# Loads of the last stage issued inside the edge loop, and the tiles laid out anew

### What is the reference?

```python
# x: (16, 1024, 256); adj: (1024, 1024), used as A_a and A_m; all float32
pre_u = einsum('bud,dk->buk', h_t, W1[:d])
pre_v = einsum('bvd,dk->bvk', h_t, W1[d:])
hidden = relu(pre_u[:, :, None, :] + pre_v[:, None, :, :] + b1)
S = sigmoid(einsum('buvk,ko->buvo', hidden, W2)[..., 0] + b2[0])
a_t = einsum('buv,bud->bvd', S * A_a, h_t)
m_t = einsum('uv,bud->bvd', A_m, h_t) * h_t
z_t = beta1*h_t + beta2*(einsum('bvd,de->bve', a_t, Wa) + ba) + beta3*(einsum('bvd,de->bve', m_t, Wm) + bm)
```

### What does the change do?

`first_u` and `first_v` move to the bottom of the freed memory and are taken over by hWa tiles 1 and 2; the tables that only the set-up uses come next and are taken over by the third gate tile `masked2`. SyncE issues the load of hWa 1 at block `n_blk - 4`, of hWa 2 and raw 2 at `n_blk - 3`, of hWa 3 at `n_blk - 1`, of hWa 4 and raw 3 after the last block's matmuls, all ahead of its wait for the scatters. hWa 5 to 7 stay where they were. GpSimd no longer waits for the scatters. The base of z for vt = 0 is loaded by ScalarE's queue at t = 1 and not at t = 5.

```diff
--- before
+++ after
+        rows_scope = ctx.enter_context(ExitStack())
+        first_u = sb("first_u", [P, ROW], fp32r, scope=rows_scope)
+        first_v = sb("first_v", [P, ROW], fp32r, scope=rows_scope)
         work = ctx.enter_context(ExitStack())
+
         ident = sb("ident", [P, P], scope=work)
         ones = sb("ones", [1, P], scope=work)
-        group_sign = sb("group_sign", [P, EG], scope=work)
-        mixed_sign = sb("mixed_sign", [P, GW], scope=work)
-        own_sign = sb("own_sign", [P, NG], scope=work)
         slot_row = sb("slot_row", [P, SLOTS], scope=work)
         slot_next = sb("slot_next", [P, SLOTS], scope=work)
-        idx_all = sb("idx_all", [P, TILES, NBLK], i32, scope=work)
-        left_u = sb("left_u", [P, LEFT], i32, scope=work)
...
         restart = sb("restart", [P, N], scope=work)
         above = sb("above", [P, P], scope=work)
         above_half = sb("above_half", [P, P], scope=work)
         row_weight = sb("row_weight", [P, 2], fp32r, scope=work)
...
         left_base = sb("left_base", [P, LEFT], scope=work)
+        left_tmp = sb("left_tmp", [P, 3, LEFT], scope=work)
         ones_col = sb("ones_col", [P, 1], scope=work)
+        own_sign = sb("own_sign", [P, NG], scope=work)
+
+        group_sign = sb("group_sign", [P, EG], scope=work)
+        mixed_sign = sb("mixed_sign", [P, GW], scope=work)
+        idx_all = sb("idx_all", [P, TILES, NBLK], i32, scope=work)
+        left_u = sb("left_u", [P, LEFT], i32, scope=work)
+        left_v = sb("left_v", [P, LEFT], i32, scope=work)
+        left_at = sb("left_at", [P, LEFT], i32, scope=work)
...
         places = sb("places", [P, 2 * SLOTS], fp32r, scope=work)
-        first_u = sb("first_u", [P, ROW], fp32r, scope=work)
-        first_v = sb("first_v", [P, ROW], fp32r, scope=work)
...
+            def edges_scattered(eng):
+
+                for i in range(RING_S):
+                    eng.wait_ge(scattered[i], 16 * TILES * ((n_blk - i + RING_S - 1) // RING_S))
+                eng.wait_ge(left_scattered, 16 * LEFT)
+
+            def load_hidden(sp, t):
+                sp.dma_start(hWa_all[t], hWa_dram[:, t * P:(t + 1) * P, :].rearrange("b p d -> p b d")).then_inc(hWa_loaded[t], 16)
+
+            def load_raw(sp, k):
+                vt, t = divmod(k, NT)
+                sp.dma_start(raw[k % RAW], sum_uv[t * P:(t + 1) * P, vt * P:(vt + 1) * P, :]).then_inc(raw_loaded[k % RAW], 16)
...
                         sp.dma_start(hWa_ahead, hWa_dram[:, 0:P, :].rearrange("b p d -> p b d")).then_inc(hWa_loaded[0], 16)
-                for i in range(RING_S):
-                    sp.wait_ge(scattered[i], 16 * TILES * ((n_blk - i + RING_S - 1) // RING_S))
-                sp.wait_ge(left_scattered, 16 * LEFT)
+                    if n == n_blk - VG:
+                        load_hidden(sp, 1)
+                    if n == n_blk - VG + 1:
+                        load_hidden(sp, 2)
+                        sp.wait_ge(raw_added, 2)
+                        load_raw(sp, 2)
+                    if n == n_blk - 1:
+                        load_hidden(sp, 3)
+                sp.wait_ge(filled_d, ND * n_blk)
+                sp.wait_ge(filled_a, NA * n_blk)
+                load_hidden(sp, 4)
+                sp.wait_ge(raw_added, 4)
+                load_raw(sp, 3)
+                edges_scattered(sp)
...
                         pool.wait_ge(left_a, LA * LEFT)
                         TT(masked_ahead[k][:, :, some].rearrange("p b v -> p v b"), raw[k][:, some, :], of_v[:, some, :],
                            ALU.add).then_inc(raw_added, 1)
-                for i in range(RING_S):
-                    pool.wait_ge(scattered[i], 16 * TILES * ((n_blk - i + RING_S - 1) // RING_S))
-
         work.close()
+        rows_scope.close()
...
             GM, ADJ, MASKS = 4, 5, 2
-            hWa_all = [hWa_ahead, *[sb(f"hWa_all{t}", [P, B, D], scope=phase)[:] for t in range(1, NT)]]
+
+            def hidden(t):
+                return sb(f"hWa_all{t}", [P, B, D], scope=phase)[:]
+
+            hWa_all = [hWa_ahead, hidden(1), hidden(2)]
+            masked = [*masked_ahead, sb("masked2", [P, B, P], scope=phase)[:]]
+            adj_b = [*adj_first, *[sb(f"adj_b{i}", [P, P], scope=phase) for i in range(2, ADJ)]]
             of_vs = [of_v[:, 0:HV, :], of_v[:, HV:P, :], sb("of_v_next", [P, HV, B], scope=phase)[:]]
-            adj_b = [*adj_first, *[sb(f"adj_b{i}", [P, P], scope=phase) for i in range(2, ADJ)]]
-            masked = [*masked_ahead, *[sb(f"masked{i}", [P, B, P], scope=phase)[:] for i in range(2, GM)]]
+            masked.append(sb("masked3", [P, B, P], scope=phase)[:])
+            hWa_all += [hidden(t) for t in range(3, NT)]
...
                         if t == 1 and vt:
                             sp.wait_ge(raw_added, 2 * (k - RAW) + 1)
                             load_of_v(sp, 2 * vt + 1, of_vs[(2 * vt + 1) % 3])
-                        if k >= RAW:
+                        if k >= 2 * RAW:
                             sp.wait_ge(raw_added, 2 * (k - RAW + 1))
                         if t == 3 and vt + 1 < NT:
                             load_of_v(sp, 2 * vt + 2, of_vs[(2 * vt + 2) % 3])
-                        if k >= RAW:
-                            sp.dma_start(raw[k % RAW], sum_uv[t * P:(t + 1) * P, vt * P:(vt + 1) * P, :]).then_inc(raw_loaded[k % RAW], 16)
+                        if k >= 2 * RAW:
+                            load_raw(sp, k)
                         if k >= 2:
                             waits(sp, gate_masked, MASKS * (k - ADJ + 1))
                             sp.dma_start(adj_b[k % ADJ][:], adj[t * P:(t + 1) * P, vt * P:(vt + 1) * P]).then_inc(adj_loaded[k % ADJ], 16)
-                        if 1 <= k < NT:
-                            sp.dma_start(hWa_all[t], hWa_dram[:, t * P:(t + 1) * P, :].rearrange("b p d -> p b d")).then_inc(hWa_loaded[t], 16)
+                        if 5 <= k < NT:
...
@@ -1637,7 +1669,9 @@
                                 last.then_inc(gate_made, 1)
                         if t == 2 and vt:
                             store(vt - 1)
-                        if t == 5:
+                        if t == (5 if vt else 1):
+                            if vt == 0:
+                                edges_scattered(act)
                             load_base(vt)
```

More of the change, by code:

```diff
@@ L99, in gnn_edges_kernel @@
         ones = sb("ones", [1, P], scope=work)
-        group_sign = sb("group_sign", [P, EG], scope=work)
-        mixed_sign = sb("mixed_sign", [P, GW], scope=work)
-        own_sign = sb("own_sign", [P, NG], scope=work)
         slot_row = sb("slot_row", [P, SLOTS], scope=work)
         slot_next = sb("slot_next", [P, SLOTS], scope=work)
-        idx_all = sb("idx_all", [P, TILES, NBLK], i32, scope=work)
-        left_u = sb("left_u", [P, LEFT], i32, scope=work)
-        left_v = sb("left_v", [P, LEFT], i32, scope=work)
-        left_at = sb("left_at", [P, LEFT], i32, scope=work)
         restart = sb("restart", [P, N], scope=work)
@@ L135, in left_indices @@
             link(STT(out=out_at, in0=u_, scalar=float(N), in1=v_, op0=ALU.mult, op1=ALU.add))
-        left_tmp = sb("left_tmp", [P, 3, LEFT], scope=work)
         with ExitStack() as phase:
@@ L1229, in gnn_edges_kernel @@
         with ExitStack() as phase:
+            v_t = [first_v, *[sb(f"v_t{i}", [P, ROW], fp32r, scope=phase) for i in range(1, VG)]]
             u_t = [first_u, sb("u_t1", [P, ROW], fp32r, scope=phase)]
-            v_t = [first_v, *[sb(f"v_t{i}", [P, ROW], fp32r, scope=phase) for i in range(1, VG)]]
             pk = [places, *[sb(f"pk{i}", [P, 2 * SLOTS], fp32r, scope=phase) for i in range(1, PKS)]]
@@ L1557, in last_sp @@
                             sp.dma_start(adj_b[k % ADJ][:], adj[t * P:(t + 1) * P, vt * P:(vt + 1) * P]).then_inc(adj_loaded[k % ADJ], 16)
-                        if 1 <= k < NT:
-                            sp.dma_start(hWa_all[t], hWa_dram[:, t * P:(t + 1) * P, :].rearrange("b p d -> p b d")).then_inc(hWa_loaded[t], 16)
+                        if 5 <= k < NT:
+                            load_hidden(sp, t)
             def last_pool(pool):
```

### What does the profiler show before the change?

The page is one execution under the profiler, slowest core; times in us unless marked ns, Lnnn a source line. Parts: engine busy times, 40 slices in busy tenths (PEclk is TensorE's granted clock), DMA queues, the critical chain, the costliest instruction groups (busy, mean ns, idle before and its releaser), DMA issues.

```text
span 3442.2 us, 56132 instructions
## 1 busy us (share of the span) xinstructions
PE 3354.5 (97%) x14230; PEld 2617.6 (76%) x14230; DVE 2837.3 (82%) x4857; ACT 2338.0 (68%) x14070; POOL 1833.4 (53%) x2379
## 2 busy tenths in 40 slices
PE   7999999999998999999999999999999999789999
PEld 5667667676666888788878888878878888678888
DVE  5566765766546999999999999999999999569897
ACT  1212121211116999899999999999999999788997
POOL 3222222221115667656666666666765665678886
PEclk9999999999998999999999999999999999999999
DMA  7876776767669557765675766676757657587775
GB/s 271 296 260 240 264 259 243 283 248 255 234 205 233 138 122 177 166 161 125 156 169 128 177 142 167 159 165 140 183 132 169 148 114 186 202 288 251 263 258 191
DMA packets 345403, 685.81 MB, mean 199 GB/s; under 512 B 38990, under 2 KB 252856, under 8 KB 323512
## 3 DMA queue, kind: packets, MB, share of 16 engines
q1 hardware_dynamic: 289088, 594.50, 59.9%
q0 software_dynamic: 21504, 53.31, 5.0%
q10 hardware_dynamic: 34480, 34.34, 2.9%
HBM read 444.01 MB, written 256.18 MB: 203 GB/s over the span
## 4 chain that ended last, share of the span: by engine, by line
PE 58%; DVE 8%; issue 2%; POOL 1%; DMA 1%; ACT 0%; SPq 0%; POOLq 0%
PE psum_d L1313 15%; PE psum_d L1314 15%; PE z_psum L1610 11%; PE psum_a L1313 9%; PE psum_a L1314 9%; DVE group_sum L1355 4%; DVE late_sum L1352 1%; DVE mixed L1359 1%; DMA shared<-sum_dram 1%; DVE left_mixed L1359 1%; DVE group_sum L1380 1%; DVE left_sum L1355 1%; POOL shared L1572 0%; POOL masked L1572 0%; ACT shared L1634 0%
## 5 line engine op out<-in xcount | busy, mean ns | idle before, releaser
L1411 ACT ACTIVATE junk<-psum_a 128x128 f32<-128x128 f32 x6144 | 1606.7, 292 | 205.8 <-PE psum_a L1314 112.8
L1411 ACT ACTIVATION_READ_ACCUMULATOR junk<-psum_a 128x1 f32 x6144 | 1366.1, 223 | 0.0
L1355 DVE TENSOR_REDUCE group_sum<-psum_d 128x56 f32<-128x896 f32 x1024 | 1112.2, 1086 | 90.6 <-PE psum_d L1314 47.3
L1314 PE MATMUL psum_d<-v_t,pk 128*128 128x512 f32 x1920 | 753.4, 392 | 0.0
L1463 POOL DMA_INDIRECT sum_dram<-total,idx_all x512 | 505.9, 988 | 228.0 <-POOL total L1474 124.1
L997 POOL TENSOR_TENSOR own<-whole 128x256 f32<-128x256 f32 x128 | 125.9, 983 | 754.3 <-DVE own_mixed L789 420.5
L1313 PE MATMUL psum_d<-u_t,pk 128*128 128x512 f32 x1280 | 503.0, 393 | 3.8 <-issue 2.8
L687 PE MATMUL wide<-shared,h 128*128 128x512 f32 x1024 | 482.2, 593 | 0.0
L746 ACT COPY whole<-ring 128x256 f32<-128x256 f32 x128 | 47.6, 372 | 630.5 <-PE ring L659 630.5
L1314 PE MATMUL psum_a<-v_t,pk 128*128 128x512 f32 x1152 | 452.7, 393 | 0.0
L1314 PEld LDWEIGHTS psum_d<-v_t,pk 128*128 128x128 f32 x1920 | 360.8, 188 | 79.9
(11 more groups left out here) (234 smaller groups left out, 6256.9 us busy)
## 6 DMA issues: line engine op xcount, KB each, us to landing
rows_dram<-split SPq DMA_DIRECT2D x128, 512.0 KB, 3.2
sum_dram<-zero SPq DMA_DIRECT2D x128, 512.0 KB, 4.1
u_t<-rows_dram SPq DMA_DIRECT2D x64, 1024.0 KB
shared<-sum_dram SPq DMA_DIRECT2D x64, 1024.0 KB, 6.2
first_u<-rows_dram SPq DMA_DIRECT2D x62, 1024.0 KB
pk<-pick_dram SPq DMA_DIRECT2D x448, 128.0 KB
whole_dram<-whole SPq DMA_DIRECT2D x128, 256.0 KB, 3.4
pick_dram<-first_v SPq DMA_DIRECT2D x128, 256.0 KB, 3.0
```

Of the source, the lines that this page charges most:

```text
L1314: return nc.tensor.matmul(dst, pk[n % PKS][:, SLOTS + at:SLOTS + at + P], part(v_t[jj][:], b, LB), start=False, stop=True)
L1355: nc.vector.tensor_reduce(out_[:, :, 1:EG], in_[:, :, GW:LATE].rearrange("p b (g k) -> p b g k", k=GW), AX, ALU.add, apply_absolute_value= ...
L1411: last = nc.scalar.activation(junk[:, a % RING_A, k * LATE:(k + 1) * LATE], psum_a[a % RING_A][:, k * LATE:(k + 1) * LATE], ACT.Abs, accum ...
```

### How fast was the old version?

| what | before |
|---|---|
| median of 3 (lowest to highest) | 3439.96 us (3439.62 to 3442.63) |
| profiled execution, own time | 3444.2 us |
| its span in the trace | 3442.2 us |
| mean granted clock of TensorE | 0.992 |
| PE busy | 3354.5 us (97%) |
| DVE busy | 2837.3 us (82%) |
| ACT busy | 2338.0 us (68%) |
| POOL busy | 1833.4 us (53%) |
| DMA, mean over the span | 199 GB/s |

### Faster or slower?

The kernel now needs 0.68% less time.

| what | before | after |
|---|---|---|
| median of 4 each | 3440.53 us | 3418.95 us (3416.6 to 3420.33) |
| ratio to before, 95% interval | 1 | 0.9932 (0.992 to 0.9944) |
| profiled execution, own time | 3444.2 us | 3419.18 us |
| its span | 3442.2 us | 3416.8 us |
| start of k=0 on TensorE | 2961.69 us | 2960.89 us |

What follows compares the result with a forecast made beforehand. Transfers were taken to bound the hand-over from edge loop to last stage. The engine chain put k=9 28 us earlier, ceiling 33; 27 us were taken, giving 3413 us, 8 times in 10 between 3404 and 3424.

Steps and rivals of the forecast that it cites:

- What bounds the hand-over: Between edge loop and k=9, nine steps need 64 us but take 104; 40 us are lost to transfers.
- The edge loop does not get longer: In the edge loop, TensorE was already full with far busier DMA engines, so early loads should not lengthen it.
- The way to the slower side: Last four edge-loop blocks: early 2 MB loads hold back scatters and operands, giving 3450 us; slower had chance 0.03.
- Everything behind k=9 only shifts: After k=9 in the last stage, everything is bound by TensorE and only moves earlier.
- Bytes over rate: At the hand-over, 10 MB moved earlier at 389 GB/s are 26 us of the full DMA stretch.
- The base of z: At k=8, TensorE waits 7.24 us for the drain of z, whose base was also fetched late.
- TensorE's own way to k=9: From k=0 to k=9: TensorE starts k=8 near 3021, k=9 near 3030; without any wait, k=9 at 3025.
- That chain: GpSimd adds raw 2 by 2970; ScalarE, at 6.2 us a tile and held 2 us, ends k=8 near 3017.

Runs made afterwards that it cites:

- the six variants: Six follow-up variants of the changed kernel, with early loads put back, GpSimd held before its adds of k=3, or hWa 5 to 7 not loaded; 3413.92 to 3439.44 us.

### Why was the prediction right, and which term was too small?

The main cause of the outcome is that the last stage began with a queue of transfers, and that 8 MB of it, the hWa tiles 1 to 4, are now issued before the stage's first step: tiles 1 to 3 while TensorE still works on the edge loop, tile 4 while it waits for k=0. With the loads of those four tiles alone put back, the kernel took 3439.44 us, against 3442.11 us for the kernel before run beside it and 3418.95 us with the change. With only those four moved it took 3426.94 us, against 3441.42 us for the kernel before run beside it.

- **What bounds the hand-over.** The prediction said that transfers hold it, and that 40 of 104 us are lost to them between the edge loop's end and step k=9. Right behind k=0: TensorE's waits from k=0 to k=9 fell from 23.7 us to 4.4 us, and its steps lost another 5 us less, most of it to the lower clock. Not right for the 7.44 us ahead of k=0, which are among the 40: TensorE waited there for VectorE's multiply of k=0 and VectorE 5.11 us for ScalarE, with the raw sum of k=0 loaded before, and the wait is 7.49 us after the change. The forecast did not count on winning them.
- **The edge loop does not get longer.** Right: TensorE was busy 20.00 of 20 us and 10.00 of 10 while the DMA engines ran at 258 and 187 GB/s, and its step k=0 began 0.8 us earlier than before. The way to the slower side, held-back scatters, did not come.
- **Everything behind k=9 only shifts.** Right: 384.26 us before, 383.95 after, and 383.9 to 384.0 in the six variants.
- **Bytes over rate.** 10 MB at 389 GB/s, 26 us, came near the 24.3 us from k=0 to k=9, but that is partly luck: the 24.3 us are not a sum of parts, and at their end TensorE and not the DMA engines set the pace. The raw sums and the base without the hWa tiles shortened that distance by 3.3 us, the hWa tiles alone by 14.5, all together by 24.3. The two early raw sums are used up in 9.3 us, and the next one then waits behind hWa tiles: with those put back GpSimd idled 21.75 us for raw 4.
- **The base of z.** The prediction counted its late load behind the 7.24 us wait at k=8. That was wrong: with the base put back to its old place the kernel took 3416.67 us and had no wait of note at k=8. VectorE drains z right behind its multiply of k=8, so the drain waits for the raw sum of k=8. This costs the forecast no time, only a reason.
- **TensorE's own way to k=9.** This is the term of the sum that was mis-sized. The prediction took k=8 to wait for ScalarE, done with it near 3017 us, which put TensorE's k=8 near 3021 and k=9 near 3030, 68.3 us behind k=0 (3030 less 2961.7). That chain came close: ScalarE was done with k=8 at 3018.5 us, halfway through its 12.43 us from 3012.23, and VectorE at 3020.03. (It was held for 5.5 us in all and not for 2; the terms as written, 2970 plus seven tiles of 6.2 us plus 2, add up to 3015.) But TensorE was not there: it began k=8 at 3025.94, without a gap since k=1. Its nine steps took 71.96 us, 3.7 more than the 68.3: 62.2 at the full clock, 5.4 more at the lower clock in k=0 and k=1, and 4.41 of waiting ahead of k=1. The prediction's only figure for this way, 3025 us for k=9 without any wait, counts nine steps at the full clock and puts both of these at nothing. The wait came since one multiply of k=1 took 9.42 us and not 1.2, while GpSimd, now free of its wait, made four adds in a row.
- **What that wait is worth.** With GpSimd held for a moment, so that k=1 started at once, the time stayed at 3418.84 us, and TensorE waited 5.81 us at k=8. But the hold also put off the loads behind it (raw 5 left 16.5 us after k=0 and not 13.0), and VectorE was done with k=8 63.3 us after k=0 and not 59.1, so most of that wait is likely the hold's own. With hWa 5 to 7 left out as well, the wait at k=8 fell to 2.05 us and the time to 3413.92 us. What the 4.41 us alone are worth stays open; by an estimate at most 5 us, since with data as the change has them k=8 could begin 60 us after k=0 (59.1 and 0.8 for the first drain) and begins 65.1 us after it.
- **The size.** 27 us were forecast, and the medians are 21.6 us apart (19 to 28 us by the interval of the ratio); 3418.95 us lies in the upper half of the range of 3404 to 3424. Of the 5.4 us that are missing the way to k=9 has 2.9: it began at 3032.85 us and not at 3030. The profiled execution of before, from which all terms were read, was 3.7 us above its median, which is enough for the rest; which stretch of it was long is not known.

### What carries over to other kernels?

When a stage begins with full DMA engines and the one before it ends with them idle, issue into the idle stretch what the first steps use, and put the transfers that stand ahead of others in the same queue first: the large tiles here, since the small raw sums gained little without them. Before counting a saved wait in full, add up the way of each engine to the same point, its lower clock and its waits with it: here the chain through ScalarE was ready 5 us before TensorE. An engine that is set free runs into others: ask what it will now do in one go, and who is waiting beside it. And when you hold an engine to test this, look at what the hold puts off.

### What did the runs show of the hardware that was not expected?

A multiply of VectorE that takes 1.23 us by itself took 4.79 us beside a run of two GpSimd adds and 9.42 us beside a run of four, each time ending 1.1 us behind the last add; with no add beside it, it took 1.23 us at the same point of the kernel, though the DMA engines were 0.94 busy. It began while the run was under way and ended only when the run was over. GpSimd's adds took 2.3 us each and were not slowed. Later in the stage, adds and multiplies seem to take turns: from 3100 to 3300 us the medians of the multiplies, by tile, are 2.49 to 3.38 us, and many pairs of adds take about 6.6 us (3.23 and 3.34 from 3033.15), where two alone take 4.7.

In the Trainium skill, the page "SBUF — State Buffer", section "SBUF: two separate sides", says that GpSimd and a VectorE operation with two inputs in SBUF want the same pair of ports, and that the one that comes first holds it for its whole instruction. The 3.38 us agree with one add (2.3 us) ahead of one multiply (1.2 us). The 9.42 us do not: there the multiply was shut out for four instructions and not one. Why it seems to get its turn in the later steps and got none here was not tried and stays open.

The granted clock after an idle stretch, in the changed kernel (stretch, length, TensorE's busy us, clock, DMA share, GB/s):

```profile
2974.00:2975.00 1.00, 0.00 (x0) 0.50 1.01 418
...
2979.00:2980.00 1.00, 1.00 (x4) 0.51 1.01 420
2980.00:2981.00 1.00, 1.00 (x6) 1.00 0.94 329
```

It had fallen to 1.2 GHz while TensorE waited for k=1 and came back to 2.4 GHz only 5 us after the step had begun, so k=1 took 9.54 us and not 7.07. In the kernel before, the steps behind waits of 4.50, 5.16 and 7.24 us took 8.86, 8.68 and 9.55 us; of two steps behind a wait of 3.15 us one took 8.83 and the other 7.14.
